# Spreading the last stage of sixteen blocks evenly over a graph-and-attention kernel

## What was changed

The time at which the tail of block f is put into the list has a fourth lower bound: a straight line from 12 units after all residual blocks are ready (f = 0) to 100 units before the last block is mixed (f = 15). The other three bounds (50 after the tail ahead, the block mixed, its own residual blocks ready) stay. No instruction is added or removed; what changes is where the tail's 26 stages stand among the others in each queue, and with that which `G` bank each stage gets.

```diff
     t0 = 0
+    res_at = max(ready[f] for f in RES_BLOCKS) + 12
     for f in range(NB):
         need_res = [r for r in RES_BLOCKS if BLOCKS[r][1] < BLOCKS[f][2] and BLOCKS[f][1] < BLOCKS[r][2]]
-        t0 = max(t0 + 50, mixed_at[f], max(ready[r] for r in need_res) + 12)
+        t0 = max(t0 + 50, mixed_at[f], max(ready[r] for r in need_res) + 12,
+                 res_at + (mixed_at[NB - 1] - 100 - res_at) * f / (NB - 1))
         for name, *d in TAIL:
             at(t0 + d[f == NB - 1], name, f)
```

## The computation

```python
x = x + gnn(adj, layernorm(x))      # x: (8, 1024, 128), adj: (8, 1024, 1024)
x = x + ffn(layernorm(x))

def gnn(A, X):                      # 25 first neighbours of each row, elementwise maximum, one linear layer
    vals, idx = top_k(where(A != 0, -arange(N), -inf), 25)
    agg = X[idx].max(axis=2)        # (maximum with 0 where a row has at most 25 neighbours)
    return relu(concat([X, agg]) @ W + b)

def ffn(x):                         # 4 heads of 32, 4 query experts each
    sx = einsum('bsh,ndh->bnsd', x, hl_w) + hl_b
    q, k, v = ...                   # per head, four q for one k and v
    out = causal_softmax(q k^T * sqrt(32)) v
    mixed = gate-weighted sum of the four experts
    resid = sx[arange(nh), arange(nh)]      # head n of batch n, the same for all 8 batches
    hn = layernorm(mixed + resid)           # from here on: the tail
    hx = layernorm(fc2(relu(fc1(hn))) + hn)
    return hx * softmax(hx @ fgate_w.T)     # one weight for each head
```

## Baseline

| | before |
|---|---|
| time, median of 3 runs | 2663.61 us (2645.82 to 2664.55) |
| profiled execution: time | 2652.93 us |
| profiled execution: span | 2651.1 us |
| PE busy | 1987.8 us (75%) |
| DVE (VectorE) busy | 1875.1 us (71%) |
| ACT (ScalarE) busy | 1682.1 us (63%) |
| POOL (GpSimd) busy | 1623.4 us (61%) |

### One profiled run, no edit

How to read it: one execution, slowest core, us unless ns; L and a number is a source line. 1 busy time by engine, 2 the same in 40 slices (tenths; PEclk the granted TensorE clock), 3 DMA queues, 4 the chain that set the end, 5 groups by cost and what they waited for, 6 DMA issues and landing times.

```text
span 2651.1 us, 33923 instructions
## 1 busy us (share of the span) xinstructions
PE 1987.8 (75%) x10860; PEld 1010.7 (38%) x10860; DVE 1875.1 (71%) x2739; ACT 1682.1 (63%) x3928; POOL 1623.4 (61%) x1632
## 2 busy tenths in 40 slices
PE   0014857776788798887888878888888789889985
PEld 0012423433343344443443434444444444444432
DVE  8998778586887688866867678876656565645542
ACT  0003637574676577765767667766887777878872
POOL 7775577777777777675655757766777767600000
PEclk9999858697798789887888888978998988999996
DMA  4456555656566656555546456555566656532210
GB/s 114 97 101 159 117 130 112 126 117 138 122 140 131 128 121 148 129 122 111 123 116 134 111 130 135 136 125 108 110 137 124 138 107 136 99 94 62 77 30 20
DMA packets 203208, 305.80 MB, mean 115 GB/s; under 512 B 44596, under 2 KB 103416, under 8 KB 203032
## 3 DMA queue, kind: packets, MB, share of 16 engines
q1 hardware_dynamic: 151832, 198.68, 26.7%
q0 software_dynamic: 51200, 104.96, 26.2%
HBM read 239.48 MB, written 62.95 MB: 114 GB/s over the span
## 4 chain that ended last, share of the span: by engine, by line
PE 37%; DVE 26%; ACT 13%; issue 11%; POOL 7%; DMA 5%; SPq 2%; ACTq 0%; DVEq 0%; POOLq 0%
DVE mx L1062 7%; PE MX L827 7%; PE PVO L870 7%; POOL fetched L550 7%; ACT MX L661 6%; PE G L854 5%; DVE top L1008 4%; DVE fetched L1020 4%; PE PVO L767 4%; DVE score L1010 3%; ACT probs L650 3%; DMA k_st<-sx_cols 2%; PE G L812 2%; PE MX L834 2%; PE G L857 1%
## 5 line engine op out<-in xcount | busy, mean ns | idle before, releaser
L550 POOL DMA_INDIRECT fetched<-table,index x1600 | 1610.5, 1007 | 686.2 <-issue 478.6
L1062 DVE TENSOR_REDUCE mx<-MX 128x1 fp32r<-128x896 f32 (+6 forms) x704 | 721.4, 1027 | 452.2 <-PE MX L834 446.8
L650 ACT ACTIVATE probs<-G 128x512 f32<-128x512 f32 (+1 forms) x1216 | 680.0, 578 | 394.1 <-PE G L857 246.0
L661 ACT ACTIVATE MX<-MX,mx 128x128 f32<-128x128 f32 (+7 forms) x1024 | 736.2, 723 | 222.2 <-DVE mx L1062 219.0
L827 PE MATMUL MX<-k_st,q_st 96*128 96x512 f32 (+3 forms) x1536 | 539.7, 439 | 192.2 <-ACT MX L661 157.6
L854 PE MATMUL G<-q_st,k_st 97*128 97x512 f32 (+3 forms) x1536 | 614.3, 448 | 77.1 <-ACT probs L650 18.8
L767 PE MATMUL PVO<-still 128*128 128x256 bf16 x1440 | 430.6, 299 | 26.0 <-DMA k_st<-sx_cols 26.0
L870 PE MATMUL PVO<-probs,v_sb 128*32 128x512 f32 (+3 forms) x3072 | 378.9, 569 | 26.7 <-ACT probs L650 25.1
L827 PEld LDWEIGHTS MX<-k_st,q_st 96*128 96x128 f32 x1536 | 284.1, 223 | 288.9 <-ACT MX L661 226.5
L854 PEld LDWEIGHTS G<-q_st,k_st 97*128 97x128 f32 x1536 | 297.5, 213 | 140.3 <-ACT probs L650 32.6
L1008 DVE MAX8 top<-score 128x8 f32<-128x1024 f32 x256 | 312.7, 1222 | 2.7
(11 more groups left out here) (150 smaller groups left out, 1516.1 us busy)
## 6 DMA issues: line engine op xcount, KB each, us to landing
q_st<-q_cols SPq DMA_DIRECT2D x192, 256.0 KB
adj_t<-in_adj SPq DMA_DIRECT2D x64, 512.0 KB
q_cols<-q_hl SPq DMA_DIRECT2D x64, 512.0 KB
fetched<-table,index POOLq DMA_INDIRECT x1600
rep<-sx_cols SPq DMA_DIRECT2D x256, 64.0 KB
k_st<-sx_cols SPq DMA_DIRECT2D x192, 64.0 KB
sx_cols<-sx_hl SPq DMA_DIRECT2D x16, 512.0 KB, 3.9
xa<-in_x SPq DMA_DIRECT2D x8, 512.0 KB
```

What stands on the lines that cost most here:

```text
L550: pool.indirect_dma_start(fetched[k % 2][:, r, :], None, table[k // T][:, :], bass.IndirectOffsetOnAxis(ap=index[:, k % IDX, r:r + 1], axi ...
L650: act.activation(probs[k % NP][:, 0:ne * w], gbank("score", k)[:, 0:ne * w], ACT.Exp)\
L661: last = act.activation(MX[k % 2][:, base:base + n_cols], MX[k % 2][:, base:base + n_cols], ACT.Exp, bias=mx[j % 2][:, e, t:t + 1].bitcast ...
L1062: dve.tensor_reduce(mx[j % 2][:, e0:e0 + ne, t], src, AX.X, ALU.max, negate=True).then_inc(mx_dve, 1)
```

## On the chip

The kernel now needs 1.2% more time.

The changed kernel took 2682.72 us (median of 5 runs, 2675.55 to 2699.57); the kernel before took 2651.23 us (median of 5 runs, 2635.95 to 2664.55). The ratio is 1.0118, with a 95% interval of 1.0086 to 1.015: slower by 1.2%.

What follows compares the result with a forecast made beforehand. A pipeline of in-order queues, not one engine, was taken to bound the middle. Of 61.8 us of gather waits 20 to 25 would go, most given back on PE, leaving 10: 2664 - 10 = 2654 us, range 2628 to 2682.

Steps and rivals of the forecast that it cites:

- the crowded middle: From 1055 to 1520 us gathers waited 61.8 us for the reduction freeing their buffer; perhaps 20 to 25 us would go.
- most of it is given back ... and about 10 us reach the end: Before the last gather, PE, near 0.85 busy everywhere, must still do the moved work; about 10 us saved remain.
- the work of a tail: Twelve ScalarE operations and as many on VectorE, about 8 us each; some 30 us per engine moves later.
- the prediction's own case for a slowdown: From 1925 us, four moved tails cost 6 to 8 us each of PE's time or new queue waits.
- The strongest way to the other side: From 1925 us, PE and ACT least idle: four tails add up to 28 us, about 2692 us; slower by over 1%: 0.17.
- The last tails: At the end, tails 13 to 15 stay put; the last still begins near 2620 us, so nothing is gained.

## Review

### Why the prediction was wrong

The forecast was 2654 us (2628 to 2682), ten less than the 2664 us then measured for the kernel before, and most likely within 1% of it. The changed kernel took 2682.72 us, where the kernel before took 2651.23 us beside it: 1.2% more.

**The main cause.** The change moves tails (the last stage of each of the 16 blocks) to later places, and there they cost more than they saved where they left. Every profiled execution was cut at the same exponentials of attention into five stretches of equal attention work; in the kernel before the cuts lie at 1062, 1639, 2000 and 2346 us. A tail has 24 matmul records, and by them its work is counted in each stretch. The last stretch holds 3.9 tails in every kernel. Each ratio is to the kernel before as run beside that one (2651 to 2656 us).

| kernel | time, us | ratio to before | second stretch: tails, us | third | fourth |
|---|---|---|---|---|---|
| before | 2651.23 | 1 | 7.1, 577.3 | 2.8, 360.4 | 2.1, 346.1 |
| changed: all tails on one line | 2682.72 | 1.0118 | 4.1, 548.9 | 4.1, 388.5 | 3.9, 370.1 |
| the first eight spread, the rest in their old places | 2661.31 | 1.0028 | 5.8, 562.1 | 4.2, 381.8 | 2.1, 346.6 |
| tails 8 to 11 alone held back | 2683.30 | 1.0113 | 7.1, 570.9 | 1.1, 361.3 | 3.9, 370.2 |
| changed, but tails 0 to 3 in their old places | 2673.81 | 1.0077 | 4.0, 543.4 | 4.1, 385.5 | 3.9, 368.3 |
| changed, with tails 4 to 11 another 40 units later | 2693.41 | 1.0155 | 4.0, 545.7 | 4.0, 391.5 | 4.1, 376.4 |
| tails 10 and 11 alone held back | 2661.61 | 1.0014 | 7.1, 567.9 | 2.8, 360.5 | 2.1, 356.9 |
| tails 8 and 9 alone held back (10 follows) | 2676.42 | 1.0079 | 7.1, 570.1 | 1.1, 364.2 | 3.9, 363.3 |

In the changed kernel the third stretch gives back what the second saves (28.2 and 28.4 us), and the fourth, with 3.9 tails for 2.1, is 24.0 us longer: that is the loss. With only the first eight spread the second and the third trade in the same way (15.2 us shorter, 21.4 us longer), the fourth is as before, and 1.0028 is left. With only tails 8 to 11 held back, the second stretch keeps its tails, the third loses 1.75 of them and isn't shorter (361.3 for 360.4 us), the fourth takes them and is 24.1 us longer, and the kernel took 2683.30 us, as much as the changed one. With only tails 10 and 11 held back neither stretch's share of tails changes, and no loss can be told. In all eight kernels a third or fourth stretch with more tails than before is longer, by 17.1 to 31.1 us.

**Where those us are.** In the fourth stretch of the changed kernel TensorE is busy 20.4 of the 24.0 us more. Left without the tails' matmuls its busy time there is 282.5 us before and 292.6 us after. So the 1.75 tails more add 10.3 us of their own, and 10.1 us is the other matmuls taking longer, at a mean granted clock of 0.89 for 0.92; the last 3.6 us are idle. With tails 8 to 11 alone held back the two parts are 12.8 and 10.8 us, with tails 8 and 9 alone 13.2 and 5.6 us.

**Right: the crowded middle was relieved.** It was said that the gathers wait there for the vector reduction that frees their buffer, and that 20 to 25 us of it would go: between 1055 and 1520 us this wait fell from 61.8 to 37.3 us. The work that took 577.3 us took 548.9 us with three tails fewer, and by its end the changed kernel was 32 us ahead (1607.1 for 1639.4 us).

**Wrong: "most of it is given back ... and about 10 us reach the end".** This is the step that failed. It took for granted that moved work costs later at most what it saves earlier. Three tails saved 10.7 us each where they left and cost 17.2 us each where they came; 52.2 and 2.7 us (the last stretch) less 32.4 make 22.5 of the 22.6 us between the two spans. What the receiving stretches had room for was not asked: TensorE was already busy for 0.86 of both.

**Right: the work of a tail; wrong: its price.** It was put at about 8 us on ScalarE and on VectorE, and at 6 to 8 us on TensorE in the prediction's own case for a slowdown. Measured, a tail keeps ScalarE busy 7.7 us and VectorE 5.7 us. On TensorE it is about 7 us: the busy time of the second stretch before is 479.0 us with the matmuls of its 7.1 tails and 429.6 us without them. The durations of a tail's matmul records add up to 11.9 us, but the records overlap. For one product of a tail (ns min/median/max), and then one pair of its records at each level of the clock (start, us for both):

```profile
L919 PE MATMUL G<-t_fx,w_fc x32: 590/593/1192, 1069.8 to 2627.3; 128*128 128x512 f32 x32
1809.74 1.02 PE L919 MATMUL G<-t_fx,w_fc 128*128 128x512 f32 x2
2626.30 2.04 PE L919 MATMUL G<-t_fx,w_fc 128*128 128x512 f32 x2 [3.10 <-ACT t_fx L710]
```

There are 32 records for 16 such products, so two for each, and two of 0.593 us take 1.02 us together. Against 7 us of TensorE's work a tail cost 17.2 us in the changed kernel; in the fourth stretch alone 24.0 us for 1.75 tails are 13.7 us each.

**The strongest way to the other side: the right direction, a number met by luck.** It named up to 28 us, to 2692 us, from four tails put behind 1925 us, and gave a slowdown of over 1% a chance of 0.17. The price of 6 to 8 us for each is too low, and the saving of 32 us ahead isn't taken off in that sum; the two errors nearly cancel. Four tails at 8 us would be 32 us, and 2692 us lay outside the stated range. And TensorE's busy time didn't single that stretch out: 234.2 of 275 us from 1925 us, 235.8 in the 275 us ahead of it.

**The last tails.** Their order was left as it was, as said, and the last stretch took 305.0 to 308.2 us in all eight kernels; but it begins later, and the last tail began at 2642.3 us and not near 2620.

**The clock's part.** In the emptier third stretch the clock fell where tails were missing, from 0.90 to 0.86, in both of the kernels that held tails 8 and 9 back with the first eight in their old places. The tails' own matmuls took 11.0 us less of TensorE there, but its other work took 5.3 and 8.4 us longer, so that it was busy only 5.6 and 2.6 us less, and it was idle over 6 us more. This is how the room went unused; it is not shown to be why. Mean clocks move by themselves too: in the first stretch, in five kernels with the same order up to there, they were 0.81 to 0.85. The levels in the records are 0.5 and 1.0 of full speed only, which are 1.2 and 2.4 GHz. The Trainium skill says on the page "TensorE: Matmul & The Clock Gate", section "What's actually happening", that the clock is gated between just two states according to how busy the engine has lately been; the two levels, and the pair of records of 1.02 and 2.04 us, agree with it. Why the clock fell in either case wasn't tried.

**What stays open.** First, how much of the 24 us is the number of tails and how much their exact place: with tails 10 and 11 in their late places and 2.1 tails as before, the fourth stretch took 356.9 us in its one profile, and with tails 4 to 11 forty units later than in the changed kernel the loss grew by a further 10 us at nearly the same number. In every kernel with 3.9 or more tails there, tails 8 and 9 also stand 146 units or more later than before, and no run fills that stretch without moving them; nor does any hold the `G` banks fixed while the order changes. Second, what sets the pace behind 1639 us. It isn't shown to be the gathers: they waited 29.0 us in the third stretch before, and no gather stands behind 822 us in the chain that ended last, in any of the eight kernels. Third, the profiles' own noise, several us for a stretch: the first stretch took from 1058.2 to 1068.8 us in the eight kernels, and the second, with one and the same order, 577.3 us in the kernel before but 567.9 to 570.9 us in three others, so up to 9 us of the early saving can be chance. The number of tails is read from single profiles; the ratios are not.

### What to carry to other kernels

Before work is moved out of a crowded stretch, ask how full the engine that it needs most is where it goes. Here the receiving stretches had TensorE busy for 0.86 of the time: the work of 1.75 tails, about 12 us of TensorE, cost 17.1 to 24.1 us when it was put into one of them, and taken out of the one ahead it won nothing. Even spacing by schedule units isn't even spacing by room. To find the price of a moved piece, cut two traces at the same instructions and count the moved work in each stretch by its records, not by where each piece begins: by their beginnings one tail seemed to have changed stretches where the work of 1.75 had. And take an engine's busy time with and without the piece's instructions; a sum of the durations of overlapping matmul records made 11.9 us out of 7. The Trainium skill, page "Perfetto Trace Analysis", section "Optimization Strategy", holds that a kernel with several regimes may gain when they are interleaved; here the spreading across regimes cost 1.2%, so the "may" is to be checked against the room of the receiving one.

### What the runs showed of the hardware that was not expected

With the work of 1.75 tails, 11.0 us of TensorE's busy time, gone from a stretch of 360.4 us, the mean granted clock there was 0.86 for 0.90 in two kernels, TensorE's other work took 5.3 and 8.4 us longer, and the length stayed within 4 us (361.3 and 364.2 us): the freed time went into slower matmuls and idle time. A 128x512 product of f32 operands shows as two records of 593 ns at the upper clock level that overlap, 1.02 us together, and 2.04 us together at the lower level; VectorE's operation on a tile of that size takes 0.68 us.
